# Rotary attention: row maxima from half-height products of two heads at a time, both pairs of a key tile ahead of its value product

**Profile.** One profiled execution on the slowest core, in us unless ns is written; L12 is line 12 of the kernel. 1 busy time (PEld: TensorE's weight loads), 2 busy tenths in 40 slices (PEclk: granted clock), 3 DMA queues, 4 the chain that ended last, 5 costly groups with the idle time before them and its releaser, 6 DMA issues.

```text
span 2193.8 us, 32911 instructions
## 1 busy us (share of the span) xinstructions
PE 1797.5 (82%) x12814; PEld 784.7 (36%) x12814; DVE 1336.4 (61%) x2794; ACT 1342.1 (61%) x1331; POOL 33.7 (2%) x82
## 2 busy tenths in 40 slices
PE   5867588888888775873976679999999999998388
PEld 4445311111111364552655423333333333332356
DVE  5685600000000464667877788888888888882687
ACT  1023599999999533221756536666666666667266
POOL 2000000000000000100000000000000000000000
PEclk9978799999999897885998989999999999999589
DMA  1000000000000000010000000000000000000100
GB/s 50 1 15 0 0 1 1 1 1 1 1 1 1 6 0 0 2 39 0 1 6 1 1 0 1 1 1 1 1 1 1 1 1 1 1 1 1 38 1 20
DMA packets 10520, 11.05 MB, mean 5 GB/s; under 512 B 1984, under 2 KB 8480, under 8 KB 10400
## 3 DMA queue, kind: packets, MB, share of 16 engines
q1 hardware_dynamic: 10400, 9.36, 1.5%
HBM read 8.25 MB, written 1.05 MB: 4 GB/s over the span
## 4 chain that ended last, share of the span: by engine, by line
PE 55%; ACT 18%; DVE 15%; issue 11%; DMA 0%; ACTq 0%; DVEq 0%; SPq 0%
ACT BIG L1223 13%; PE banks L1102 11%; PE banks L1056 11%; PE banks L1083 10%; PE banks L991 3%; PE banks L975 2%; PE banks L635 2%; DVE BIG L1802 2%; PE banks L825 2%; DVE W4K L1974 2%; PE banks L1029 1%; PE banks L586 1%; PE banks L910 1%; PE banks L914 1%; PE banks L800 1%
## 5 line engine op out<-in xcount | busy, mean ns | idle before, releaser
L1329 ACT ACTIVATE probs<-banks 128x1024 f32<-128x1024 f32 x512 | 496.3, 1021 | 265.1 <-PE banks L1083 264.6
L1958 DVE TENSOR_REDUCE W4K<-banks 128x1 f32<-128x512 f32 x944 | 590.2, 684 | 80.3 <-PE banks L1056 76.7
L1223 ACT ACTIVATE BIG<-banks 128x1536 f32<-128x1536 f32 x342 | 459.4, 1585 | 2.6 <-PE banks L663 2.5
L1056 PE MATMUL banks<-BIG 128*128 128x512 f16 x1024 | 350.1, 391 | 15.4 <-DVE W4K L1974 12.7
L1083 PE MATMUL banks<-BIG 128*128 128x512 f16 x1024 | 304.3, 380 | 4.0 <-DVE W4K L1983 2.5
L675 PE MATMUL banks<-BIG 128*32 128x512 f32 x2048 | 275.8, 611 | 6.0 <-DVE W4K L1643 5.6
L1102 PE MATMUL banks<-probs,W4K 128*32 128x512 f32 x2048 | 272.7, 605 | 0.4 <-ACT probs L1329 0.4
L1056 PEld LDWEIGHTS banks<-BIG 128*128 128x128 f16 x1024 | 80.7, 99 | 297.0 <-DVE W4K L1958 210.8
L663 PE MATMUL banks<-BIG 32*128 32x512 f16 x1024 | 134.4, 387 | 61.7 <-ACT BIG L1223 61.5
L1643 DVE COPY W4K<-banks 128x512 f32<-128x512 f32 x16 | 11.1, 691 | 268.0 <-PE banks L675 268.0
L1083 PEld LDWEIGHTS banks<-BIG 128*128 128x128 f16 x1024 | 97.4, 98 | 129.8 <-ACT probs L1329 22.2
(11 more groups left out here) (326 smaller groups left out, 1929.5 us busy)
## 6 DMA issues: line engine op xcount, KB each, us to landing
BIG<-in_m_w SPq DMA_DIRECT2D x2, 1024.0 KB, 5.6
BIG<-W4K SPq DMA_DIRECT2D x64, 1.0 KB
out<-X SPq DMA_DIRECT2D x1, 1024.0 KB, 5.1
a_proj<-in_a_proj SPq DMA_DIRECT2D x16, 1.0 KB
BIG<-in_f_B SPq DMA_DIRECT2D x1, 256.0 KB, 2.8
BIG<-in_f_A SPq DMA_DIRECT2D x1, 256.0 KB, 3.1
a_proj<-in_r_wr SPq DMA_DIRECT2D x1, 256.0 KB, 2.8
W4K<-in_r_br SPq DMA_DIRECT2D x1, 256.0 KB, 3.0
```

The source lines that it names most:

```text
L1056: return pe.matmul(bank, RQ[:, head, tile * P:(tile + 1) * P], RK[:, head, c * CT:(c + 1) * CT], start=True, stop=True)
L1223: act.activation(cprobs[:, m % CRING:m % CRING + w, :], banks[:, m % (2 * CW):m % (2 * CW) + w, :], ACT.Exp, scale=1.0 / (S_COS * S_COS * ...
L1329: act.activation(probs[:, kt % 2, 2 * half:2 * half + 2, :], banks[:, 2 * half:2 * half + 2, :], ACT.Exp, scale=1.0 / (S_ROT * S_ROT * (DH ...
L1958: dve.tensor_reduce(mxp[:, n // MCH % 2, n % MCH:n % MCH + 1], bank, AX, ALU.max).then_inc(ring_taken, 1)
```

**Starting point.**

| what | number |
|---|---|
| time, median of 3 | 2198.15 us (2197.19 to 2198.36) |
| the profiled execution: its own time, its span | 2195.9 us, 2193.8 us |
| mean granted TensorE clock, whole span | 0.922 |
| TensorE busy, VectorE busy, ScalarE busy, whole span | 1797.5, 1336.4, 1342.1 us |
| attention, 1600 to 1700 us: TensorE, VectorE, ScalarE busy, granted clock | 99.94, 88.77, 68.66 us, 1.00 |
| preparation of the stacks, 1130 to 1200 us: the same | 43.74, 44.81, 32.34 us, 0.85 |
| reductions of the maxima (L1958): number, mean of one | 944, 684 ns |
| exponentials (L1329): number, mean of one | 512, 1021 ns |
| preparation, VectorE per token tile, means of L1913, L1918, L1922, L1924, L1926, L1927, L1929, L1931, L1933 | 689, 694, 287, 287, 693, 284, 420, 285, 294 ns |

**Reference program.**

```python
q = (x @ Wq + bq).reshape(B, S, H, Dh)          # H 16, Dh 8, S 2048
k = (x @ Wk + bk).reshape(B, S, H, Dh)
v = (x @ Wv + bv).reshape(B, S, H, Dh)
r = (x @ Wr + br).reshape(B, S, H, Dr)          # Dr 32
q = jnp.concatenate([q, r], axis=-1)
k = jnp.concatenate([k, r], axis=-1)
scores = jnp.einsum('bqhd,bkhd->bhqk', q * scale, k)
attn = jax.nn.softmax(scores, axis=-1)
out = jnp.einsum('bhqk,bkhd->bqhd', attn, v).reshape(B, S, H * Dh)
return out @ Wo + bo
```

**Patch.** The stacks are laid out anew: each holds 128 rows in two halves of 64, and the 64 rows of one half hold, for the head that belongs to it, the terms that its maximum is made of. A maximum is then taken from a product over 64 rows, and the products of two heads are issued one behind the other on the upper and the lower rows, into two banks next to each other, which VectorE reduces in one instruction of 2 x 512 columns. There are two such pairs per key tile, through a ring of two pairs of banks (4 to 7), and both stand behind the four scores and ahead of the values. The scores keep three banks instead of four and are waited for one by one, three ahead; ScalarE takes one exponential of 512 columns per head. VectorE builds the stacks with other copies and subtractions, and the scaling goes into the instructions that take the projections out of the banks.

```diff
@@ constants
+HALF = P // 2
+R_HI, Q_HI, R_LO, Q_LO = 0, RD, RD + DH, RD + DH + RD // 2
-LEAD = 16
-RING = 3
+MPR = MCH // 2
+LEAD = MPR // 4
@@ TensorE
-            def ring_bank():
+            def ring_banks():
 
                 nonlocal turn
-                if turn >= RING:
-                    pe.wait_ge(ring_taken, turn - RING + 1)
+                if turn >= 2:
+                    pe.wait_ge(ring_taken, turn - 1)
                 turn += 1
-                return ps[5 + (turn - 1) % RING]
+                return 4 + 2 * ((turn - 1) % 2)
...
-            def attend_scores(i, u):
-
-                if u == 0:
+            def attend_scores(m):
+
+                if m >= HG * NT * NB:
+                    return
+                i, kt, j = m // (HG * NT), m // HG % NT, m % HG
+                if m % (HG * NT) == 0:
                     pe.wait_ge(mrow_ready, 16 * HG * (i + 1))
-                if i * 2 * NT + u >= 2:
-                    pe.wait_ge(rexp_done, i * 2 * NT + u - 1)
-                for j in range(2):
-                    head = i // NC * HG + 2 * (u % 2) + j
-                    mm = pe.matmul(ps[2 * (u % 2) + j], RK[:, head, u // 2 * P:(u // 2 + 1) * P],
-                                   RQ[:, head, i % NC * CT:(i % NC + 1) * CT], start=True, stop=True)
-                mm.then_inc(rscore_psum, 1)
-
-            def max_chunk(n):
+                if m >= 3:
+                    pe.wait_ge(rexp_done, m - 2)
+                head = i // NC * HG + j
+                pe.matmul(ps[m % 3], RK[:, head, kt * P:(kt + 1) * P], RQ[:, head, i % NC * CT:(i % NC + 1) * CT],
+                          start=True, stop=True).then_inc(rscore_psum, 1)
+
+            def max_pair(n):
 
                 if n is not None:
-                    b, j, t, c = chunk_of(n)
-                    bank = ring_bank()
-                    max_scores(bank, b // NC * HG + j, b % NC * TPC + t, c).then_inc(ring_psum, 1)
+                    b, hp, t, c = pair_of(n)
+                    bank, tile = ring_banks(), b % NC * TPC + t
+                    for k in range(2):
+                        rows, head = slice(HALF * k, HALF * k + HALF), b // NC * HG + 2 * hp + k
+                        mm = pe.matmul(ps[bank + k], RQ[rows, head, tile * P:(tile + 1) * P], RK[rows, head, c * CT:(c + 1) * CT],
+                                       start=True, stop=True)
+                    mm.then_inc(ring_psum, 1)
...
-            attend_scores(0, 0)
-            attend_scores(0, 1)
+            for m in range(3):
+                attend_scores(m)
             for i in range(NB):
                 for kt in range(NT):
-                    ahead = chunks_at(i, kt)
-                    last = kt == NT - 1
-                    if i < NB - 1 or not last:
-                        attend_scores(i + last, 0 if last else 2 * kt + 2)
-                    max_chunk(ahead[0])
-                    if i < NB - 1 or not last:
-                        attend_scores(i + last, 1 if last else 2 * kt + 3)
-                    max_chunk(ahead[1])
+                    ahead = pairs_at(i, kt)
+                    m = HG * (i * NT + kt) + 3
+                    for k in range(HG):
+                        attend_scores(m + k)
+                    max_pair(ahead[0])
+                    max_pair(ahead[1])
                     attend_values(i, kt)
-                    max_chunk(ahead[2])
-                    max_chunk(ahead[3])
@@ ScalarE
-                    for half in range(2):
-                        act.wait_ge(rscore_psum, i * 2 * NT + 2 * kt + half + 1)
-                        act.activation(probs[:, kt % 2, 2 * half:2 * half + 2, :], banks[:, 2 * half:2 * half + 2, :], ACT.Exp,
+                    for j in range(HG):
+                        m = HG * (i * NT + kt) + j
+                        act.wait_ge(rscore_psum, m + 1)
+                        act.activation(probs[:, kt % 2, j, :], ps[m % 3], ACT.Exp,
                                        scale=1.0 / (S_ROT * S_ROT * (DH + RD) ** 0.5)).then_inc(rexp_done, 1)
@@ VectorE, stacks of one token tile
-                    dve.tensor_tensor(rr, ps[5 + t % 2], r_br, ALU.add).then_inc(r_taken, 1)
+                    dve.scalar_tensor_tensor(rr, ps[5 + t % 2], S_ROT, r_br, ALU.mult, ALU.add).then_inc(r_taken, 1)
...
+                    steps.mark(dve.tensor_copy(both_halves(rq, R_HI, RD), r3.unsqueeze(2).broadcast_to([P, H, 2, RD])))
+                    steps.mark(dve.tensor_copy(both_halves(rq, Q_HI, DH), q3.unsqueeze(2).broadcast_to([P, H, 2, DH])))
+                    steps.mark(dve.tensor_copy(own_half(rk, Q_HI, DH, 0), k3.rearrange("p (g k) d -> p g k d", k=2)))
+                    steps.mark(dve.tensor_copy(rk[:, :, Q_LO:Q_LO + DH], k3))
+                    steps.wait()
+                    dve.tensor_copy(own_half(rk, R_HI, RD, 0), rq[:, :, R_HI:R_HI + RD].rearrange("p (g k) w -> p g k w", k=2))
+                    steps.mark(dve.tensor_tensor(both_halves(rq, R_LO, RD // 2), r3.rearrange("p h (a w) -> p h a w", a=2),
+                                                 rq[:, :, R_HI:R_HI + RD].rearrange("p h (a w) -> p h a w", a=2), ALU.subtract))
+                    dve.tensor_tensor(rq[:, :, Q_LO:Q_LO + DH], q3, rq[:, :, Q_HI:Q_HI + DH], ALU.subtract)
+                    dve.tensor_tensor(own_half(rk, Q_HI, DH, 1), k3.rearrange("p (g k) d -> p g k d", k=2),
+                                      rk[:, :, Q_LO:Q_LO + DH].rearrange("p (g k) d -> p g k d", k=2), ALU.subtract)
+                    steps.done(dve.tensor_tensor(own_half(rk, R_HI, RD, 1), r3.rearrange("p (g k) w -> p g k w", k=2),
+                                                 rq[:, :, R_HI:R_HI + RD].rearrange("p (g k) w -> p g k w", k=2), ALU.subtract))
+                    dve.tensor_copy(both_halves(rk, R_LO, RD // 2), rq[:, :, R_HI:R_HI + RD].rearrange("p h (a w) -> p h a w", a=2)).then_inc(rstack_ready, 1)
@@ VectorE, maxima
-                    bank = ring_bank()
-                    dve.tensor_reduce(mxp[:, n // MCH % 2, n % MCH:n % MCH + 1], bank, AX, ALU.max).then_inc(ring_taken, 1)
+                    b, hp, t, c = pair_of(n)
+                    bank, col0 = ring_banks(), (2 * hp * TPC + t) * NC + c
+                    dve.tensor_reduce(mxp[:, b % 2, col0:col0 + TPC * NC + 1:TPC * NC], banks[:, bank:bank + 2, :], AX,
+                                      ALU.max).then_inc(ring_taken, 1)
```

More of the change, by code:

```diff
@@ L46, with pairs_at, pair_of, first_units @@
 MCH = HG * TPC * NC
-LEAD = 16
-RING = 3
[L51 to L61, removed]
+MPR = MCH // 2
+LEAD = MPR // 4
+def pairs_at(i, kt):
+    first = MPR * (i + 1) + LEAD + 2 * kt
+    return [n if n < MPR * NB else None for n in (first, first + 1)]
+def pair_of(n):
+    b, r = divmod(n, MPR)
+    hp, r = divmod(r, TPC * NC)
+    return b, hp, r // NC, r % NC
+def first_units():
+    ahead = [(1, 2 * hp + k, t) for hp, t in ((0, 0), (0, 1)) for k in range(2)]
+    return [(0, j, t) for j in range(HG) for t in range(TPC)] + [None] + ahead
 def ring_turns():
@@ L68, in ring_turns @@
         for kt in range(NT):
-            for n in chunks_at(i, kt):
+            for n in pairs_at(i, kt):
                 turn += n is not None
@@ L1045, in _ @@
             turn = 0
-            def ring_bank():
+            def ring_banks():
                 nonlocal turn
-                if turn >= RING:
-                    pe.wait_ge(ring_taken, turn - RING + 1)
+                if turn >= 2:
+                    pe.wait_ge(ring_taken, turn - 1)
                 turn += 1
-                return ps[5 + (turn - 1) % RING]
-            def max_scores(bank, head, tile, c):
-                return pe.matmul(bank, RQ[:, head, tile * P:(tile + 1) * P], RK[:, head, c * CT:(c + 1) * CT], start=True, stop=True)
+                return 4 + 2 * ((turn - 1) % 2)
             def max_rows(bank, b):
@@ L1061, in max_rows @@
                 return pe.transpose(bank[0:32, 0:P], mxq, ident[:, :])
-            for u in range(HG * TPC + 1 + LEAD // NC):
+            for u, unit in enumerate(first_units()):
                 if u >= 2:
                     pe.wait_ge(first_taken, u - 1)
-                if u == HG * TPC:
+                if unit is None:
                     max_rows(ps[4 * (u % 2)], 0).then_inc(first_psum, 1)
                 else:
-                    b, j, t, _ = chunk_of(NC * (u if u < HG * TPC else u - 1))
+                    b, j, t = unit
+                    head, tile = b // NC * HG + j, b % NC * TPC + t
@@ L1070, in _ @@
                     for c in range(NC):
-                        mm = max_scores(ps[4 * (u % 2) + c], b // NC * HG + j, b % NC * TPC + t, c)
+                        mm = pe.matmul(ps[4 * (u % 2) + c], RQ[:, head, tile * P:(tile + 1) * P], RK[:, head, c * CT:(c + 1) * CT],
+                                       start=True, stop=True)
                     mm.then_inc(first_psum, 1)
-            pe.wait_ge(first_taken, HG * TPC + 1 + LEAD // NC)
-            def attend_scores(i, u):
```

(88 more changed lines are left out.)

**Effect.** Slower: a run takes 1.7% more time than it did.

| | before | after |
|---|---|---|
| time, median of 4 runs each | 2197.67 us (2196.21 to 2198.36) | 2235.06 us (2233.49 to 2236.27) |
| ratio, 95% interval | | 1.0171 (1.0153 to 1.0188) |
| span of the profiled execution | 2193.8 us | 2232.4 us |
| mean granted TensorE clock | 0.922 | 0.922 |

The kernel is 37 us slower. Part 5 of the page after shows that TensorE and VectorE have less to do for the maxima, and that ScalarE's exponentials are now twice as many and a little over half as long. Each line gives an instruction's number, busy us, mean ns of one, and the engine's idle time before it with what ended most of it.

What follows compares the result with a forecast made beforehand. The prediction took a loop of waits between ScalarE's last exponential and TensorE's in-order queue to bound each key tile. Its terms, +24, +7 and +9 us, gave 2198 + 40 = 2238 us, range 2203 to 2278.

Steps and rivals of the forecast that it cites:

- The step of a key tile: Attention: the loop of waits takes 2.82 to 2.93 us per key tile, likeliest 0.10 longer on about 238 tiles, +24 us.
- VectorE beside the loop: Attention, per key tile: VectorE's load estimated at about 2.35 us; the loop shows in neither engine's load.
- Side by side: Products for the maxima: small-row products overlap, as 1024 of 387 ns occupy only 134.4 us; two pairs take 0.43 us.
- The last tiles: Last 18 key tiles, without pairs: loop about 2.4 us where ScalarE's two exponentials allowed about 2.0, +7 us.
- the stacks' preparation: Ahead of the attention: more 512-column VectorE subtractions, 0.7 us for each of 16 tiles, nearly all on the path, +9 us.
- The way to the other side: Attention: looser loop, engine loads set about 2.45 us per tile, 90 us less, near 2125 us; chance of faster 0.12.
- the 2.3 us that the prediction counted for TensorE: Attention, per key tile: TensorE's work falls to 4 x 0.22 + 2 x 0.22 + 1.00 = 2.3 us.
- The clock: TensorE now waits, so its clock may sag; no size given, left to the range 2203 to 2278 us.

**Why the prediction was right, and the term that was mis-sized.**

The main cause of the 37 us (2197.67 to 2235.06, ratio 1.0171, 1.0153 to 1.0188) is a loop of waits that the new order closes once per key tile. The fourth score of a step waits for the bank that the last exponential of the key tile frees. TensorE takes its instructions in order, so both pairs and the values stand behind that score, and only behind them comes the score that the next tile's last exponential needs. With the pairs alone moved to the other side of the fourth score the loop is cut, and the kernel takes 2158.09 us, 77 us less than the changed kernel and 40 us less than before (ratio 0.9819).

- **The step of a key tile.** The prediction put the loop at 2.82 us, or 2.93 where the change of row height costs as much as the one behind the values. The chain of waits after runs at 2.94 us (last exponentials at 1700.34 and 1703.28), and the four half-height products take 0.54 us instead of 0.43: the change of height is paid. It expected about 0.10 us more per tile, and blocks of 16 tiles grew from 46.01 to 47.98 us, 0.12 per tile. A plain step grew by 0.11; the other 0.26 us per block are in the two steps where a transposition waits for VectorE's reduction; the prediction did not have their growth. With these reductions halved a block took 47.52 us.
- **One exponential in the loop, not four.** With every exponential halved in width (0.60 to 0.38 us each) the step fell by 0.22 us and the kernel to 2181.63 us: the saving of one. The four together cost ScalarE more than the two wide ones did (530.8 us against 496.3 over the kernel), but it had room: 69.9 us busy of 100.
- **VectorE beside the loop.** Halving its reductions, 252 us of work, changed the kernel by 6.6 us, to 2228.43 us, nearly all of it in those two steps per block.
- **Side by side.** The prediction took from another layer's 32-row products that half-height products overlap. With full-height products in the same places the kernel took 2305.29 us in its one run: the four products 0.86 us instead of 0.54. The gain that the change was to bring is there, 70 us; the new order, banks, exponentials and stacks cost 107.5 us together, and the difference is the 37 us measured. The Trainium skill, page "TensorEngine Tiling (Array Packing)", section "Theoretical Speedup", gives up to 2x for a small dimension of at most 64, here the 64 rows; the trace has 0.86 to 0.54, a factor of 1.6, with one change of shape in the 0.54.
- **The last tiles.** The prediction counted 18 tiles without pairs; there are 20 (the 944 half-height products, four to a tile, cover 236 of 256). Without pairs it put the loop at about 2.4 us, where ScalarE had allowed about 2.0, and the cost at 7 us. The chain of waits after, near the end of the attention, repeats every 2.40 us; the last two blocks together are 6.7 us longer.

```profile
2031.32 0.39 PE banks L1092
2031.71 0.99 PE banks L1114 x8
2032.71 0.34 PE banks L1092
2033.05 0.02 issue
2033.07 0.61 ACT probs L1337
```

- **The mis-sized term: the stacks' preparation.** It was put at +9 us, on the ground that VectorE's extra 0.7 us per token tile is nearly all on the path; no line of the trace was given for that. VectorE did get extra work: the windows view of 1155 to 1240 us has it busy for 60.70 us before and 68.10 after.

```profile
1155.00:1240.00 85.00, 61.30 (x597) 45.54 (x594) 60.70 (x160) 58.81 (x64) 0.58 (x1) 0.91 0.00 1
```

  And after:

```profile
1155.00:1240.00 85.00, 60.35 (x581) 45.64 (x582) 68.10 (x186) 56.71 (x62) 0.00 (x0) 0.90 0.00 1
```

  But the last stack was ready only 3.0 us later (its last copy starts at 1242.0 instead of 1239.0), and a tile took 5.75 instead of 5.69 us. Of the 3.0 us, 1.45 were there before the layer began, in code that the change leaves alone: the square root of the layer's statistics starts at 1136.66 instead of 1135.21. In the four kernels of the experiments, whose code is the same up to there, it starts at 1136.29 to 1139.18. So the preparation itself cost about 1.5 us. VectorE's work went mostly into its own idle time: in the chain of waits before, 1150 to 1245 us, the path is 30% transpositions on TensorE and 20% ScalarE's copies out of the banks. That work on VectorE is added does not say that it is on the path; the lines that end the waits do.
- **Errors that offset.** In the spans, all that lies ahead of the first exponential grew by 3.6 us where 9 had been forecast, so the forecast was 5.4 too high there. The first 14 of the 16 blocks grew by 28.5 us (2.8 the first, 25.7 the others) where 24 had been forecast for the tiles with pairs, so it was about 4.5 too low there. That 2238 us came so close to 2235.06 is partly luck.
- **The way to the other side.** The prediction's strongest rival was that the engines' own loads set a pace of 2.45 us, for about 2125 us. (Its own terms give 2117 us with the preparation's cost; the 2125 needs the 7 us of the last tiles too.) The loads do not set the pace here, and with the loop cut TensorE was full at 2.63 us per step, not 2.45: three changes of the array's shape at 0.10 us each come on top of the 2.3 us that the prediction counted for TensorE.
- **The clock.** The prediction left a sag to the range. None is seen: from 1300 to 2050 us the granted clock is 0.99 to 1.00 in every stretch of 50 us, although TensorE is idle for 9% of the time.

**What to carry to other kernels.**

Engine loads alone do not give the length of a step in which two engines hand buffers back and forth: add up the cycle through the in-order queue, from the release of the scarcest buffer through everything queued behind the instruction that waits for it, and compare it with the fullest engine. Work that depends on neither end of that wait belongs ahead of the waiting instruction, where it fills the wait, and not behind it, where it lengthens the loop: here one such move of 0.54 us of work per key tile was worth 77 us. To see which engine is in the loop, shorten all instructions of one kind: if the step falls by exactly the saving of one, the kind is in the loop once. That holds as long as no other limit is reached; here it fell from 2.94 to 2.72 us, still above TensorE's own work of about 2.5.

**What the hardware showed that was not expected.**

Three of the changes of TensorE's array shape cost about 0.10 us each. They are the first full-height score behind the 32-column value products (three scores in 0.76 instead of 0.65 us), the first half-height product behind a full-height score (two pairs in 0.54 to 0.56 instead of 0.43), and, with the pairs moved, one full-height score behind half-height products (0.32 instead of 0.22). That last one is why the kernel with the pairs moved ran at 2.63 us per step and not at the 2.50 expected. What the change into the value products costs can't be read off: they follow another shape in every kernel, and take 0.99 to 1.00 us in all. The Trainium skill, page "TensorEngine Tiling (Array Packing)", says under "Key Properties" that "Mode switching requires drain"; these chains agree that a switch has a price, and do not tell a drain from a weight load that can't be hidden. Which of the two it is was not tried.
